# A graph layer's message sums: placed rows that are added up afterwards, in place of adding scatters

**Profile.** How to read it: one execution, slowest core, us unless ns; L and a number is a source line. 1 busy time by engine, 2 the same in 40 slices (tenths; PEclk the granted TensorE clock), 3 DMA queues, 4 the chain that set the end, 5 groups by cost and what they waited for, 6 DMA issues and landing times. The chain is left out here.

```text
span 4238.4 us, 85839 instructions
## 1 busy us (share of the span) xinstructions
PE 3030.2 (71%) x18617; PEld 2264.5 (53%) x18617; DVE 2497.0 (59%) x14193; ACT 1872.7 (44%) x4874; POOL 2607.4 (62%) x1673
## 2 busy tenths in 40 slices
PE   0117777777777777777777777776777708999999
PEld 0015555556555555565555565555555505666666
DVE  1537777777777677777777777677777653111110
ACT  0006555565655655556566656565655500000000
POOL 0708888888888888888888888888878810000000
PEclk9757777777777777867777777777777658999999
DMA  4536666665666666666666666666666517676665
GB/s 43 146 93 102 94 93 94 96 96 95 96 91 94 95 94 97 96 93 95 94 97 95 96 95 96 89 95 97 96 94 94 69 54 293 247 284 250 254 260 210
DMA packets 628355, 515.46 MB, mean 122 GB/s; under 512 B 459450, under 2 KB 617747, under 8 KB 619476
## 3 DMA queue, kind: packets, MB, share of 16 engines
q1 hardware_dynamic: 330915, 420.22, 32.1%
q0 software_dynamic: 235456, 47.11, 24.7%
q10 hardware_dynamic: 61925, 47.34, 3.5%
HBM read 417.71 MB, written 96.70 MB: 121 GB/s over the span
## 5 line engine op out<-in xcount | busy, mean ns | idle before, releaser
L665 POOL DMA_INDIRECT msg_acc<-sums,target x1600 | 2520.9, 1576 | 598.7 <-issue 437.3
L728 PE MATMUL ps_rows<-window,dst_t 128*128 128x168 bf16 x4800 | 573.8, 300 | 478.2 <-DVE msg L973 477.3
L728 PEld LDWEIGHTS ps_rows<-window,dst_t 128*128 128x128 bf16 x4800 | 522.6, 127 | 560.7 <-issue 301.0
L1595 PE MATMUL ps_prop<-chunk,y_parts 125*96 125x504 fp8e4 (+1 forms) x3000 | 622.5, 367 | 0.0
L750 PE MATMUL ps_count<-code_hot,hi_hot 128*128 128x400 bf16 x1800 | 496.1, 392 | 172.6 <-ACT slab L831 172.6
L967 DVE TENSOR_SCALAR target<-firsts,trash 125x8 int32<-125x8 f32 x200 | 51.9, 260 | 841.9 <-DMA msg_acc<-sums,target 841.9
L738 PE MATMUL ps_sum<-msg,same 125*125 125x49 f32 x3200 | 518.7, 330 | 4.8 <-issue 4.8
L738 PEld LDWEIGHTS ps_sum<-msg,same 125*125 125x125 f32 x3200 | 511.6, 252 | 5.2 <-issue 5.2
L939 DVE TENSOR_SCALAR code_hot<-code_iota,code_in 128x400 bf16<-128x400 f16 x1800 | 502.5, 333 | 0.0
L814 ACT ACTIVATE gate<-ps_gate,adapt_cw,edge_cols 125x48 f32<-125x48 f32 x1600 | 496.8, 408 | 0.0
L1595 PEld LDWEIGHTS ps_prop<-chunk,y_parts 125*96 125x96 f16 x3000 | 361.4, 123 | 237.1
(11 more groups left out here) (186 smaller groups left out, 3352.2 us busy)
## 6 DMA issues: line engine op xcount, KB each, us to landing
chunk<-counts SPq DMA_DIRECT2D x55, 3150.0 KB, 10.0
dst_keys<-dst_rows SPq DMA_DIRECT2D x200, 250.0 KB
src_keys<-src_rows SPq DMA_DIRECT2D x200, 244.1 KB
hi_keys<-hi_rows SPq DMA_DIRECT2D x200, 244.1 KB
counts<-slab ACTq DMA_DIRECT2D x200, 200.0 KB
attr<-in_edge_attr_dram SPq DMA_DIRECT2D x200, 156.2 KB
msg_acc<-sums,target POOLq DMA_INDIRECT x1600
window<-node_parts SPq DMA_DIRECT2D x200, 126.0 KB
```

Source lines behind the costliest of these rows:

```text
L665: p.indirect_dma_start(msg_acc[k], bass.IndirectOffsetOnAxis(ap=target[:, par, i:i + 1], axis=0), sums[:, par, i, :], None, compute_op=ALU ...
L728: m = t.matmul(ps_row[:, i // RB, GW * (i % RB):GW * (i % RB + 1)], dst_t[:, par, TE * i:TE * i + P], window[:, par, k, :], start=(k == 0) ...
L1595: m = t.matmul(ps[0:2 * H, n % BANKS, 0:w], y_parts[:, s % 2, j, :], source[:, :, j, :], start=(j == 0), stop=(j == LO - 1))
```

**Timings so far.**

| what | us |
|---|---|
| median of 3 runs | 4239.96 |
| the profiled execution's own time | 4240.32 |
| its span | 4238.4 |
| TensorE busy | 3030.2 |
| VectorE busy | 2497.0 |
| ScalarE busy | 1872.7 |
| GpSimd busy | 2607.4 |

**Reference program.**

```python
h = relu(layernorm(x))
gate = silu(edge_attr @ W1.T + b1) @ W2.T + b2
gate = gate + sum(emb[atom_z[src]] * (emb[atom_z[dst]] @ adaptW.T), -1)
msg = gate * h[dst] * (cw * mj)[:, None]          # mj = node_mult[dst]
agg = segment_sum(msg, src, N)                    # N = 6250, E = 200000, H = 48
tot = segment_sum(mj, src, N)
x = x + layernorm(h + agg / clip(tot, 1e-8)) * gamma + beta
h = h0 = relu(layernorm(x))
for _ in range(5):
    h = 0.2 * (A_norm @ h) + 0.8 * h0             # A_norm from src, dst, degrees
return x + h
```

**Patch.** The adding scatters into `msg_acc` become plain indirect writes of 50-element rows (the message, its weight, the key `hi`) into eight tables `msg_tab`, each of 50 buckets of 640 rows: a bucket holds the edges of one value of `lo`, where a source is the pair (`lo`, `hi`). The place of an edge in its bucket is its rank: one matmul with a strictly triangular matrix over one-hots of `lo`, on top of running sums (`cum`). The setup zeroes the tables and counts each bucket, which sets a flag that selects the other branch when one is too full. The matrix `same` and its matmuls, `sums`, and the per-tile picks of the type go; two reductions take the picks' place, and the messages, gates and rows go in three bands. After the loop, 100 units each load 20 x 128 rows, split their values into three bf16 parts (VectorE subtracts once, GpSimd the second time), build one-hots of `hi` (14 tiles on VectorE, 6 on ScalarE), and TensorE sums them into `agg`. In the core of the diff, `sp`, `p`, `t`, `a` and `v` are SyncE, GpSimd, TensorE, ScalarE and VectorE.

```diff
+MW = H + 2
+CAP = 5 * P
+TAB_ROWS = LO * CAP
...
-    msg_acc = [nc.dram_tensor(f"msg_acc{i}", (ACC_ROWS, H + 1), F32).ap() for i in range(MTAB)]
+    msg_acc = [nc.dram_tensor(f"msg_acc{i}", (ACC_ROWS, H + 1), F32).ap() for i in range(NTAB)]
+    msg_tab = [nc.dram_tensor(f"msg_tab{c}", (TAB_ROWS + P, MW), F32).ap() for c in range(HT)]
...
+                    for table in msg_tab:
+                        for c, end in zero_pieces:
+                            a.dma_start(table[0:TAB_ROWS, :].rearrange("(p r) f -> p (r f)", p=P)[:, c:end],
+                                        zeros[:, 0:end - c]).then_inc(zeroed, 16)
...
+                    for j in range(LO):
+                        t.wait_ge(bucket_ready, j + 1)
+                        for n in range(4):
+                            m = t.matmul(ps_q[0:LO, 0:T // 4], one_column[:, LO - 1 - j:2 * LO - 1 - j],
+                                         in_bucket[:, j % 3, T // 4 * n:T // 4 * (n + 1)], start=(j == 0 and n == 0),
+                                         stop=(j == LO - 1 and n == 3))
+                        m.then_inc(bucket_mm, 1)
...
+                    link(v.tensor_copy(lo_keys, lo_c[:, :]))
+                    for j in range(LO):
+                        if j >= 3:
+                            v.wait_ge(bucket_mm, j - 2)
+                        v.tensor_scalar(in_bucket[:, j % 3, :], lo_keys, float(j), None, ALU.is_equal
+                                        ).then_inc(bucket_ready, 1)
...
+                    v.wait_ge(bucket_mm, LO)
+                    link(v.tensor_reduce(bucket_sums[:, :], ps_q[0:LO, 0:T // 4].rearrange("p (h i) -> p i h", i=HT),
+                                         AX.X, ALU.add))
+                    link(v.tensor_reduce(fullest[:, :], bucket_sums[:, :], AX.X, ALU.max))
+                    link(v.tensor_scalar(flags[0:LO, 3:4], fullest[:, :], float(CAP), None, ALU.is_gt))
...
-                    for i in range(MTAB):
-                        sp.dma_start(tabs[:, i, :], msg_acc[i][0:N, :].rearrange("(p j) f -> p (j f)", j=LO)
-                                     ).then_inc(tabs_in[i], 16)
...
+    TILES = CAP // P
+    UNIT = HT // 2 * TILES
+    WIDE = 14
+    UNITS = 2 * LO
+    RING = 3
+    RB = 3
+    BANDS = range((HT + RB - 1) // RB)
+    NBAND = len(BANDS)
+
+    def band(g):
+        return slice(RB * g, min(RB * g + RB, HT))
...
+        for c in range(HT):
+            sp.wait_ge(scattered[c], NH * SCATTERS)
+        for u in range(UNITS):
+            if u >= RING:
+                sp.wait_ge(unit_mm, u - RING + 1)
+            j = u // 2
+            for n in range(HT // 2):
+                sp.dma_start(parts_in[:, u % RING, 0, n * TILES:(n + 1) * TILES, :].rearrange("p t f -> p (t f)"),
+                             msg_tab[u % 2 * (HT // 2) + n][j * CAP:(j + 1) * CAP, :].rearrange("(p t) f -> p (t f)", p=P)
+                             ).then_inc(unit_in[u % RING], 16)
...
-        def scatter(h, par, first=False):
-            p.wait_ge(sum_sb, h + 2)
+        def scatter(h, par):
             p.wait_ge(target_ready, h + 1)
-            for i in range(HT):
-                k, turn = i % MTAB, i // MTAB
-                if turn or not first:
-                    p.wait_ge(added[k], h * ADDS + 16 * turn)
+            for g in BANDS:
+                p.wait_ge(msg_ready, h * NBAND + g + 1)
+                p.sem_inc(passed, 1)
+                for i in range(HT)[band(g)]:
+                    p.wait_ge(scattered[i], h * SCATTERS)
                     p.sem_inc(passed, 1)
-                p.indirect_dma_start(msg_acc[k], bass.IndirectOffsetOnAxis(ap=target[:, par, i:i + 1], axis=0),
-                                     sums[:, par, i, :], None, compute_op=ALU.add).then_inc(added[k], 16)
+                    p.indirect_dma_start(msg_tab[i], bass.IndirectOffsetOnAxis(ap=target[:, par, i:i + 1], axis=0),
+                                         msg[:, par, i, :], None).then_inc(scattered[i], 16)
...
+        for u in range(UNITS):
+            p.wait_ge(rest_ready, u + 1)
+            if u >= RING:
+                p.wait_ge(unit_mm, u - RING + 1)
+            rest, low = (parts_in[:, u % RING, k, :, :].rearrange("p t f -> p (t f)") for k in (1, 2))
+            p.tensor_tensor(low, rest, upper(rest), ALU.subtract).then_inc(low_ready, 1)
...
-            if not fresh:
-                t.wait_ge(msg_ready, 2 * b + par)
-            for i in range(HT):
-                for k in range(3):
-                    m = t.matmul(ps_row[:, i // RB, GW * (i % RB):GW * (i % RB + 1)], dst_t[:, par, TE * i:TE * i + P],
-                                 window[:, par, k, :], start=(k == 0), stop=(k == 2))
-            m.then_inc(rows_mm, 1)
-
-        def combine(b, par):
+            for g in BANDS:
+                if not fresh:
+                    t.wait_ge(msg_ready, (2 * b + par - 1) * NBAND + g + 1)
+                for i in range(HT)[band(g)]:
+                    for k in range(3):
+                        m = t.matmul(ps_row[:, g, GW * (i % RB):GW * (i % RB + 1)], dst_t[:, par, TE * i:TE * i + P],
+                                     window[:, par, k, :], start=(k == 0), stop=(k == 2))
+                m.then_inc(rows_mm, 1)
+
+        def rank(b, par):
+
+
             h = 2 * b + par
-            t.wait_ge(same_ready, h + 1)
-            t.wait_ge(msg_ready, h + 1)
-            t.wait_ge(sum_sb, h + 1)
-            for i in range(HT):
-                m = t.matmul(ps_sum[0:TE, (H + 1) * i:(H + 1) * (i + 1)], same[:, par, i, :], msg[:, par, i, :],
-                             start=True, stop=True)
-            m.then_inc(sum_mm, 1)
+            t.wait_ge(cum_ready, h)
+            t.wait_ge(lo_ready, h + 1)
+            out, hot = ps_rank[:, 0:HT * LO], lo_hot[:, par, :, :].rearrange("p j i -> p (j i)")
+            t.matmul(out, cap_row[:, :], stream_row[:, :, :].rearrange("o j i -> o (j i)"), start=True, stop=False)
+            t.matmul(out, one_row[:, :], cum[:, :], start=False, stop=False)
+            t.matmul(out, below[:, :], hot, start=False, stop=True).then_inc(rank_mm, 1)
+
+        def advance(b, par):
+            t.wait_ge(rank_read, 2 * b + par + 1)
+            out = ps_rank[:, 0:HT * LO]
+            t.matmul(out, one_row[:, :], cum[:, :], start=True, stop=False)
+            t.matmul(out, all_ones[:, :], lo_hot[:, par, :, :].rearrange("p j i -> p (j i)"), start=False, stop=True
+                     ).then_inc(ranked, 1)
...
                 rows(b + par, 1 - par)
-            combine(b, par)
-            if soon or par == 0:
+                rank(b + par, 1 - par)
+                types(b + par, 1 - par)
                 gates(b + par, 1 - par)
...
-            if soon:
-                types(b + 1, par)
             count_group(b, par, 3, soon)
-        t.sem_inc(sum_sb, 1)
+            if soon or par == 0:
+                advance(b + par, 1 - par)
...
+        for u in range(UNITS):
+            j, s = u // 2, u % 2
+            t.wait_ge(nodes_hot, u + 1)
+            t.wait_ge(last_nodes_hot, u + 1)
+            t.wait_ge(low_ready, u + 1)
+            if s == 0 and j >= 2:
+                t.wait_ge(agg_read, j - 1)
+            for i in range(UNIT):
+                part = parts_in[:, u % RING, :, i, :].bitcast(BF16).rearrange("p k (f two) -> p k f two", two=2)
+                m = t.matmul(ps_row[:, j % 2, 0:3 * (H + 1)].rearrange("p (k f) -> p k f", k=3),
+                             hot_nodes[:, u % RING, :, i] if i < WIDE else hot_last[:, u % RING, i - WIDE, :], part[:, :, 0:H + 1, 1], start=(s == 0 and i == 0),
+                             stop=(s == 1 and i == UNIT - 1))
+            m.then_inc(unit_mm, 1)
...
-        def combined(b, par, fresh=False):
-            h = 2 * b + par
-            a.wait_ge(sum_mm, h + 1)
-            if not fresh:
-                for g in range(MTAB):
-                    a.wait_ge(added[g], (h - 1) * ADDS)
-            a.activation(sums[0:TE, par, :, :], ps_sum[0:TE, 0:HT * (H + 1)]
-                         .rearrange("p (i f) -> p i f", f=H + 1), ACT.Copy).then_inc(sum_sb, 1)
+            m.then_inc(gate_sb, 1)
+
+        def come(b, par):
+            a.wait_ge(ranked, 2 * b + par + 1)
+            a.activation(cum[:, :], ps_rank[0:1, 0:HT * LO], ACT.Copy).then_inc(cum_ready, 1)
...
-            combined(b, par, isinstance(b, int) and b == 0)
+            come(b, par)
             if soon:
                 columns(b + 1, par)
             counted(b, par, 0)
-            if soon or par == 0:
-                gates(b + par, 1 - par, 0, 3)
             if soon:
                 hidden(b + 1, par)
+            counted(b, par, 1)
             if soon or par == 0:
-                gates(b + par, 1 - par, 3, HT)
-            for k in range(1, HG):
-                counted(b, par, k)
+                gates(b + par, 1 - par, 0)
+                gates(b + par, 1 - par, 1)
+            counted(b, par, 2)
+            if soon or par == 0:
```

(179 more changed lines are left out.)

210 lines of the change are left out of this document (122 added, 88 removed).

**Forecast.** The prediction took GpSimd's adding scatters and their waits to bound the message loop. It summed 4,240 - 610 (loop) + 150 (setup) + 310 (last stage) - 25 (old tables) = 4,065 us, range 3,900 to 4,270.

**Outcome.** The kernel now needs 1.8% more time.

The changed kernel took 4314.45 us (median of 4 runs, 4300.72 to 4319.73) against 4239.73 before: a ratio of 1.0175, with a 95% interval of 1.0149 to 1.0200. It is slower, by about 75 us, where 175 us less were forecast.

The account below looks back on a forecast made before the run.

Parts of the forecast that it names:

- the 610 that were forecast: Message loop: saving in us from about 3,110 us to 2,500, at 12.5 us for each of 200 half-batches.
- That adding scatters bound the loop at 15.6 us a half: Message loop before: GpSimd sets the pace, with eight adding scatters at 1,576 ns, 12.6 us, plus 3.0 us of waits.
- The 3.0 us a half that the prediction gave to waits for the previous addition: Message loop before, GpSimd: 3.0 us per half-batch go in waits for the previous addition to the same table.
- the gather's 1,391 ns: Loop, GpSimd: a non-adding indirect gather's time; a plain scatter near that means 11 to 12.6 us per half-batch.
- That the loop would come to 12.5 us a half: Changed message loop: 12 to 13 us per half-batch expected; at 12.5 the loop takes 2,500 us.
- "handovers": Changed loop: handovers around messages, rows, counts, gates and back, included in the 12 to 13 us per half-batch.
- That a unit of the last stage would cost 3.1 us: Last stage, reading 51 MB in 100 units: 3.1 us a unit, 310 us added.
- That TensorE would need about 3 us a unit: Last stage: 20 matmuls on TensorE take about 3 us in each of 100 units.
- Setup, 150 us forecast: Setup: zeroing 51 MB at 251 GB/s takes 204 us, starts late behind counting, partly hides; 150 us more.
- The counting, put at 65 us: Setup: 200 counting matmuls, about 65 us, delay the start of the zeroing.
- The four old tables, 25 us: After the loop: reading and adding the four old tables goes, saving about 25 us.
- The contrary case: Whole kernel: scatter stays 1,576 ns, half-batch 13.8 us, unit 4 us, zeroing adds 180: 4,445 us; slower by over 0.2%: 0.15.

**Why the prediction was wrong.**

The prediction said faster, 4,065 us; the kernel took 4314.5, slower by 75. **The main cause of the outcome:** the new stages cost 466 us (101 in the setup, 365 between loop and propagation), and the loop gave back only 388 of the 610 that were forecast, because in every half TensorE's rank matmuls waited for a copy that ScalarE made behind six operations that it does not depend on. With that copy moved ahead of them, and nothing else changed, the kernel took 4030.2 us, 4.9% faster than before.

- **That adding scatters bound the loop at 15.6 us a half: right, with one wait misread.** The adding alone was the price. In the kernel before, with the addition dropped (rows of one source then overwrite one another) and all waits kept, a half took 12.4 us and the whole 3609.3 us. The 3.0 us a half that the prediction gave to waits for the previous addition were misread: of GpSimd's 599 us idle before its scatters only 129, 0.6 us a half, ended with such an addition, and 437 show no wait; the changed kernel, which has no such waits, still has 457 us of that kind. The prediction expected a plain scatter to cost GpSimd close to the gather's 1,391 ns; it costs 981. This error was on the safe side, since GpSimd then had more room than it could use.
- **That the loop would come to 12.5 us a half: wrong, and the largest miss.** It was 13.7, so the loop saved 388 us and not 610. This is the step that failed, and without it the kernel would have been faster. The estimate summed the work of each engine and put "handovers" at a flat allowance; it did not follow ScalarE's order. There the copy `cum` stands at the head of the next half, which is behind the last codes of this one. TensorE idled 1.3 us a half for it on average (at most 2.1), and VectorE, which needs the ranks, 2.5 us (at most 3.3). The copy moved in front gives 12.2 us a half, 284 us less in all. The estimate for the engines was sound; the order was not read.
- **That a unit of the last stage would cost 3.1 us: mis-sized.** It was 3.9 us, 390 us in place of 310. The prediction took the slowest engine as the pace and let VectorE's and GpSimd's subtractions run side by side. They took turns: GpSimd's 2.64 us, then 1.05 us of VectorE's for the next unit and 0.08 us of handover are 3.77 us, the distance from start to start in 83 of 99 units. With GpSimd's subtraction left out (its share of the sums missing) a unit took 3.2 us. The round of a buffer through load, VectorE, GpSimd and TensorE does not set most units: with two buffers in place of three a unit took 5.3 us, 10.4 us from one filling of a buffer to the next, which over three buffers gives an estimate of 3.5 us a unit.
- **In that stage VectorE's subtraction took 2.1 us on average and not the 1.2 it takes alone.** It was stretched only beside GpSimd's: in 85 of 99 units it was issued while GpSimd's ran and ended 1.04 to 1.15 us after GpSimd's end; with GpSimd's left out it took 1,187 to 1,204 ns in every unit. The Trainium skill, "SBUF — State Buffer", section "Who interferes with whom", says that a VectorE instruction with two SBUF inputs contends with a GpSimd instruction that reads SBUF, and that the one issued first makes the other wait. This trace agrees for VectorE: its subtraction, issued while GpSimd's ran, took up to 2,851 ns; its compare, issued 0.16 us ahead of GpSimd's, took 1,079, and 1,086 with GpSimd's left out. Whether GpSimd's subtraction in turn waits for that compare is not shown: the compare was issued 0.15 to 0.18 us ahead of every one of them, and all took 2.63 to 2.64 us.
- **That TensorE would need about 3 us a unit: right, 2.7 us, but at the lower level of its clock.** The granted clock was 0.50, 1.2 GHz, through the whole stage, after a loop at 0.82 to 0.84. It did not set the unit, which was 3.9 us; whether the higher level would have shortened the stage was not tried.
- **Setup, 150 us forecast: 101.** The counting, put at 65 us, took TensorE 37 us, from 107.8 to 144.8, and the node rows' stores began 15 us later; it lay beside a store of code pairs that held SyncE's queue until 151.4 us. The other 86 us came while the zeroing filled the DMA engines. The prediction priced it at the propagation's 251 GB/s, 204 us; the stretch from 212 to 318 us moved 405 GB/s, at which 51 MB are 126 us.
- **The four old tables, 25 us: 25 to 31.** From the last scatter to the first propagation matmul it was 107.8 us; in the changed kernel it is 77 us from the last stage's end, and 6 us from the last scatter to that stage.
- **The contrary case was priced at 4,445 us with a half of 13.8 us, for the wrong reason.** It needed a scatter of 1,576 ns. The half came out at 13.7 with scatters of 981, from an order of work that the forecast had not looked for, so that its 13.8 came near is luck. Its 4 us for a unit, which it put down to GpSimd's subtraction, came near too. A range of 3,900 to 4,270 left that out.

What stays open: what sets the 12.2 us that remain once the copy is early. VectorE is busy 86% of that loop, and TensorE still waits at the rows for its messages and its `dst_t`; no run parts the two. Nor does one show why in 14 of 99 units of the last stage the load came late.

**What to carry to other kernels.**

When a bottleneck engine is relieved, sum the other engines' work for a lower bound only, and then walk once round the loop in each engine's own order: a short copy that another engine needs belongs ahead of longer work that nobody waits for yet. For a stage over a ring of buffers, take the slowest engine, the round of load and all links divided by the number of buffers, and the sum of any instructions of two engines that cannot run side by side; the largest of these is a lower bound. Here they were 2.9 (ScalarE), 3.5 and 3.77 us for a measured 3.9. Look in the timeline at the distances from one start of an instruction to its next: one that is the same in nearly every unit points at its cause better than an average does. And price a conversion from adding to placed writes with all of its bills: the tables must be zeroed, and every row must be read again and summed.

**What the runs showed of the hardware that was not expected.**

- An indirect scatter of 128 rows of 196 bytes cost GpSimd 1,547 ns (median) when it added and 958 ns when it wrote. The same 47.11 MB went out in 235,456 packets and 24.7% of the DMA engines' time, against 56,256 packets and 4.5%.
- Writes of zeros from SBUF to DRAM in 1,225 KB transfers, together with the other stores, reached 405 GB/s with the DMA engines busy all the time, against 251 GB/s for the propagation's reads, in which they were busy 64%.
- VectorE's f32 subtraction of 1,000 columns took 1,199 ns alone and up to 2,851 ns when issued while GpSimd was at its own; it then ended 1.04 to 1.15 us after GpSimd's end, however early it had been issued.
- TensorE was granted 0.50 of its clock over the last stage at 69% busy; where the stage ran without GpSimd's subtraction, at 68% busy, it was granted 0.74 on average.
- VectorE's products of a 400-column PSUM tile with a rearranged bf16 one-hot took 872 and 864 ns, 2.2 ns a column; the 147-column product of the rows took 301, 2.0 ns a column.
